# The three waves of weighted sums of an attention quad, issued back to back in its middle slot

## The diff under test

In each quad the three calls of `weighted`, one in each slot, are replaced by three calls in a row in the slot `r` = 1. The wait for the values of a new batch element moves from slot 3 to slot 4, where their first use now stands.

```diff
@@ -1085,10 +1085,11 @@
                             project_values()
                     if k is not None:
                         scores_for_maxima(k + 1, k + 3)
-                    if slot == 3 and parity == 0:
+                    if slot == 4 and parity == 0:
                         tally.wait(v_ready, tally.n["v_ready"])
-                    if quad > 0 or has["finish"]:
-                        weighted((quad - 1) % NQUAD, r)
+                    if r == 1 and (quad > 0 or has["finish"]):
+                        for part in range(3):
+                            weighted((quad - 1) % NQUAD, part)
                     if k is not None:
                         scores_for_maxima(k + 3, k + 4)
                     if has["prepare"] and slot == 8:
```

## The program it belongs to

```python
def _L0_xattn_ref(inp1, inp2, Wq, bq, Wk, bk, Wv, bv, rescale_with_score):
    q = (einsum('bld,ed->ble', inp1, Wq) + bq).reshape(b, l1, 16, 16)
    k = (einsum('bmd,ed->bme', inp2, Wk) + bk).reshape(b, l2, 16, 16)
    v = (einsum('bmd,ed->bme', inp2, Wv) + bv).reshape(b, l2, 16, 16)
    s = softmax(einsum('blhd,bmhd->blmh', q, k) * SCALE, axis=2)
    res = einsum('blmh,bmhd->blhd', s, v)
    res = res / sqrt(sum(s * s, axis=2))[..., None]
    return res.reshape(b, l1, -1)

x = x + _L0_xattn_ref(_layernorm(x), ctx_1024, ...)   # x: (4, 1024, 256), ctx_1024: (4, 154, 256)
x = x + _L0_ffn_ref(_layernorm(x), ...)               # 8 experts, each takes its top 1024 tokens
```

## Where the time went without the edit

| what | value |
|---|---|
| time, median of 3 runs | 792.38 us (792.14 to 792.47) |
| the profiled execution's own time | 791.92 us |
| span of the profiled execution | 790.1 us |
| TensorE (PE) busy | 700.4 us, 89% of the span |
| VectorE (DVE) busy | 578.4 us, 73% |
| GpSimd (POOL) busy | 402.2 us, 51% |
| ScalarE (ACT) busy | 374.8 us, 47% |
| mean granted TensorE clock | 0.94 |
| drain after the last chunk's waves begins | 312.86 us into the span |

### One profiled run, no edit

The page is one execution under the profiler, slowest core; times in us unless marked ns, Lnnn a source line. Parts: engine busy times, 40 slices in busy tenths (PEclk is TensorE's granted clock), DMA queues, the critical chain, the costliest instruction groups (busy, mean ns, idle before and its releaser), DMA issues.

```text
span 790.1 us, 13863 instructions
## 1 busy us (share of the span) xinstructions
PE 700.4 (89%) x4466; PEld 502.2 (64%) x4466; DVE 578.4 (73%) x1282; ACT 374.8 (47%) x723; POOL 402.2 (51%) x435
## 2 busy tenths in 40 slices
PE   4689999899989989520698999999999999999996
PEld 3344445445544533320478889798897988979896
DVE  4856887878887876568597694976949769497662
ACT  3267587677757667454152351523515235152430
POOL 1045585657656576121517628276382763827415
PEclk9589999999999999755799999999999999999999
DMA  8562464458343560410104525245252452524303
GB/s 220 131 152 81 109 173 116 120 132 217 85 116 80 157 213 1 134 60 0 54 1 120 100 81 75 66 119 100 80 74 66 119 100 80 74 65 120 47 9 45
DMA packets 58693, 76.88 MB, mean 97 GB/s; under 512 B 7168, under 2 KB 46080, under 8 KB 58624
## 3 DMA queue, kind: packets, MB, share of 16 engines
q1 hardware_dynamic: 46368, 59.64, 27.7%
q0 software_dynamic: 12288, 16.79, 12.7%
HBM read 38.12 MB, written 16.78 MB: 69 GB/s over the span
## 4 chain that ended last, share of the span: by engine, by line
PE 75%; DVE 13%; issue 5%; POOL 3%; ACT 2%; DMA 1%; SPq 0%; DVEq 0%; POOLq 0%; ACTq 0%
PE bank L1214 23%; PE bank L1198 23%; PE bank L951 5%; PE bank L970 5%; PE bank L984 3%; PE bank L988 3%; PE bank L935 3%; PE bank L993 2%; DVE copies L1495 2%; PE bank L922 2%; DVE maxes L1321 2%; PE bank L1177 2%; PE bank L1008 1%; POOL res L1724 1%; DVE kst L1287 1%
## 5 line engine op out<-in xcount | busy, mean ns | idle before, releaser
L1214 PE MATMUL bank<-w2s,hid 128*128 128x256 f32 x1536 | 192.9, 285 | 6.5 <-issue 6.5
L1214 PEld LDWEIGHTS bank<-w2s,hid 128*128 128x128 f32 x1536 | 186.5, 192 | 9.6 <-issue 9.5
L1198 PE MATMUL bank<-xt,w1s 128*128 128x512 f32 x768 | 187.2, 398 | 1.7 <-DVE xt L1633 1.7
L1715 POOL TENSOR_TENSOR sq<-ex 128x512 f32<-128x512 f32 x128 | 138.7, 1100 | 89.6 <-ACT ex L700 89.2
L1198 PEld LDWEIGHTS bank<-xt,w1s 128*128 128x128 f32 x768 | 141.7, 188 | 32.7 <-issue 1.9
L868 ACT ACTIVATE hact<-bank,b1c 128x512 f32<-128x512 f32 x128 | 88.2, 689 | 112.0 <-DVE hid L1649 57.7
L1321 DVE TENSOR_REDUCE maxes<-bank 128x3 f32<-128x462 f32 (+1 forms) x192 | 102.1, 581 | 26.1 <-PE bank L951 25.5
L1793 POOL TENSOR_TENSOR carrier<-carrier 128x1 f32<-128x1 f32 x72 | 36.5, 507 | 158.4 <-DVE tok_next L1610 118.3
L1813 POOL DMA_INDIRECT out_dram<-y,tok_now x64 | 100.0, 1562 | 13.8 <-issue 11.2
L1649 DVE TENSOR_TENSOR hid<-hact,hid 128x512 fp32r<-128x512 f32 x128 | 94.4, 738 | 1.2
L700 ACT ACTIVATE ex<-bank 128x512 f32<-128x512 f32 x128 | 72.6, 592 | 29.2 <-PE bank L970 28.8
(11 more groups left out here) (167 smaller groups left out, 886.2 us busy)
## 6 DMA issues: line engine op xcount, KB each, us to landing
qs<-qhi SPq DMA_DIRECT2D x64, 128.0 KB, 2.5
w1raw<-w_dram SPq DMA_DIRECT2D x8, 1024.0 KB, 8.0
w2raw<-w_dram SPq DMA_DIRECT2D x8, 1024.0 KB, 5.5
ks<-kst SPq DMA_DIRECT2D x96, 48.0 KB, 1.9
xc<-x_dram SPq DMA_DIRECT2D x8, 512.0 KB, 3.9
qs<-qlo SPq DMA_DIRECT2D x32, 128.0 KB, 2.5
xr<-x_dram SPq DMA_DIRECT2D x8, 512.0 KB, 5.5
out_dram<-x SPq DMA_DIRECT2D x8, 512.0 KB, 5.6
```

The lines of the kernel that those rows point to most:

```text
L1198: last = pe.matmul(HIDB[k % 4][:, :], w1s[a][:, at:at + P], xt[b][:, d, h * CT:(h + 1) * CT], start=(i == 0 and d == 0), stop=(i == 2 and ...
L1214: last = pe.matmul(YB[n % 2][:, 0:D], hid[a][:, m, n * P:(n + 1) * P], w2s[b][:, m * D:(m + 1) * D], start=(m == 0 and i == 0), stop=(m == ...
L1715: pool.tensor_tensor(sq[:, (quad % 2) * 4 + 2 * i + part, :], e, e, ALU.mult)\
```

## Timing with the edit

The edit cost 2.0% of the run time.

| | before | after |
|---|---|---|
| time, median | 792.42 us (4 runs, 792.14 to 794.86) | 809.22 us (4 runs, 808.56 to 810.90) |
| ratio, 95% interval | | 1.0196 (1.0169 to 1.0222) |
| span of the profiled execution | 790.1 us | 807.7 us |
| start of the first wave in the drain | 312.86 us | 330.75 us |

The change made the kernel slower by 16.8 us. All of it arises in attention: when the drain begins, the profiled execution is already 330.75 - 312.86 = 17.9 us behind, where the whole spans differ by 17.6 us.

The account below looks back on a forecast made before the run. The prediction took TensorE to set the pace in attention. Its terms, 10 + 5.6 + 3 - 7 = 11.6 us slower, gave about 804 us; it predicted 803.5 us, 8 times in 10 between 792 and 815 us.

Parts of the forecast that it names:

- TensorE sets the pace in attention: Attention, 35 to 312 us: TensorE idles only about 15 us, so the change pays only by making its work shorter.
- Two joints: In each of 31 quads, waves standing back to back save 0.11 us at each of two places, about 7 us.
- Chunk boundaries cost 2.5 us each: Slots 9 to 11 and 0, 1: without filler waves ScalarE runs dry, then sets the pace; 2.5 us a boundary.
- Three of seven boundaries cost nothing: TensorE already waits there for VectorE's maxima, 5.5 us in three waits, which swallows the loss; four boundaries are left, 10 us.
- Slots 2 to 8 cost 0.4 us a quad: Three maxima banks nearly bridge the bunching there; 0.4 us for each of 14 quads, 5.6 us.
- The last chunk costs 3 us: The last chunk of attention has no maxima work and adds about 3 us.
- The rival: Idle slots do not appear and joints save their full 7 us, ending at 785 us; faster by over 0.2%: chance 0.13.

## Review

### Why the kernel became slower, and where the prediction was right and wrong

The main cause: each wave of weighted sums (eight matmuls in the profile, 1.00 us) stood between two pairs of score groups and gave TensorE something to do while ScalarE emptied the two score banks with exponentials. With all three waves of a quad in its middle slot, TensorE waits in the slots that have none: 2.33 us in four waits at one chunk boundary, where one wait of 0.28 us stood before. ScalarE in turn stands idle for 1.62 us during the three waves. A chunk of tokens has twelve slots, 0 to 11; in slots 2 to 7 TensorE also computes scores for the maxima of the next chunk, which VectorE reduces. The stretch from slot 8 of a chunk to slot 1 of the next has none of these. Six such stretches lost 16.8 us net of the savings in them (the timed loss of the whole change is also 16.8 us, by chance); all other stretches together added 1.1 us. Bunching only the waves of slots 9 to 2 cost 11.4 us in a timed run, bunching only the others 8.6 us. With every exponential cut to half its columns in both kernels, the loss from bunching fell from 16.8 to 9.3 us, and its part in those six stretches from 16.8 to 8.1 us (behind attention the two kernels differ by 3.1 us the other way, unexplained). So the time of the exponentials is shown to be a cause. Its share is not: TensorE also waited 7.3 us for VectorE just ahead of these stretches in that kernel, against 1.2 us with whole exponentials, and ScalarE could catch up meanwhile. That the remaining waits come from ScalarE's other work is read from the traces alone: they are for `xn` and `xnT`, the normalised input of the next chunk and its transpose, and for exponentials queued behind ScalarE's copies.

The prediction was 803.5 us with a range of 792 to 815 us, 11 us slower; 809.2 us were measured, 16.8 us slower. Point by point:

- *TensorE sets the pace in attention, so the waves pay or cost only through TensorE's own time.* Right. Its busy time stayed at 700.4 us in all, and from 35 us to the end of the last chunk its idle time rose by 16.4 us, of 17.9 us lost.
- *Two joints (places where one wave follows another) in each of 31 quads save 0.11 us each, about 7 us.* Right in kind, a little small. Three waves took 2.72 us instead of 3.00 us at the boundary read, so 0.28 us a quad and, if all quads are like it, 8.7 us in all. The matmuls of a wave stand in the profile as 128*32, those of the scores as 128*128. From one wave to the next it was 0.89 and 0.85 us, from the last wave to the scores 0.98 us, nearly the 1.00 us of a lone wave. The Trainium skill, "TensorEngine Tiling (Array Packing)", Key Properties, says that changing the tiling mode, and not just the tile, drains TensorE; the trace agrees, as the time shrinks only where a wave follows a wave.
- *Chunk boundaries cost 2.5 us each, as ScalarE runs dry and then sets the pace.* Right mechanism, too small a size. Six boundaries lost 16.8 us net, 2.8 us each; with the 0.28 us put back that the one bunch in each of these stretches saves, it is 3.1 us each. The forecast had reckoned with slots 11, 0 and 1 and not with slot 9: with its wave gone TensorE waited 1.07 us ahead of slot 10. Emptying only the first slot of each quad, slots 9 and 0 in these stretches, lost 8.9 us there, emptying only the third 5.9 us.
- *Three of seven boundaries cost nothing, because TensorE waits there for VectorE's maxima anyway.* This step failed. The row said 5.5 us in three waits; two are of 2.6 us and one of 0.3 us, and the small one is in the first chunk. So only two boundaries could give something back. Behind each, the stretch to slot 8 was shorter by 3.1 us than before: the wait shrank from 2.63 to 1.15 us, and the clock no longer fell behind it. That these 6.3 us come near the 7.5 us which the prediction took off for three boundaries is luck, as a part of them is the clock, which the prediction did not have. A price for the clock is 1.4 us: in one run two stretches had the same wait of 2.83 us, and the one in which the granted clock stayed at 1.00 was shorter by that much.
- *Slots 2 to 8 cost 0.4 us a quad, 5.6 us for 14 quads.* Too small. The five chunks without a long wait have ten of these quads, 4.0 us by the forecast. Their stretches from slot 1 to slot 8 lost 4.7 us net; with 0.28 us put back for each of the 14 bunches in them, it is 8.6 us.
- *The last chunk costs 3 us.* The last boundary and the last chunk together lost 2.5 us net, 3.9 us with the savings of five bunches put back, against 5.5 us forecast before savings.
- *The rival, that no idle slots appear and the joints pay in full, 785 us.* It fell: the kernel became slower, and TensorE's waits for exponentials alone came to 11.8 us.

Two further runs show what may be given back. With waves 1 and 2 joined and only the third slot emptied, the kernel took 808.3 us, nearly as long as with the whole change. With waves 0 and 1 joined and only the first slot emptied it took 800.5 us, although this one loses more in the stretches from slot 8 to slot 1. The traces give the reason: it matters whether TensorE alone is late or VectorE too. Take the first of the two places with a long wait, and count from the transposes of the maxima in slot 8. With the first slot emptied, VectorE begins its maxima 20.4 us after them, as before the change, while TensorE comes 1.5 us later, so the wait shrinks to 1.16 us and the clock stays up. With the third slot emptied VectorE begins 0.7 us later itself (21.1 us after them), TensorE comes 0.5 us later, and the wait stays, at 2.86 us, with a granted clock of 0.67 behind it. Why VectorE begins later there was not tried.

### What to carry to other kernels

Work without a deadline that stands between two uses of a short ring of banks (two banks here) is not overhead to be gathered; it covers the time in which the other engine empties the banks. Joining such pieces saved 0.28 us a quad here and opened 2.33 us of waits at one boundary. Before moving filler, list for each slot that loses it what the next instruction waits for, and how long that takes on the engine that gives it; and split a total such as "5.5 us in 3 waits" into its single waits before calling any loss absorbed.

### What the runs showed of the hardware

- A wait can bring on a second loss behind it, the fall of the granted clock: 1.4 us here, between two stretches of one run that have the same single wait. After waits of TensorE of 2.63 and 2.86 us the granted clock was 0.69 and 0.67 over the next 5 us, a mixture of its levels of 1.2 and 2.4 GHz, and eight transposes took 1.91 us; after waits of 1.15 and 1.16 us they took 1.04 us, and the clock stayed at 1.00 in the window read. After two waits of 2.83 us in one run it stayed at 1.00 once and was 0.72 once, so the length of the wait alone did not decide. The Trainium skill, "TensorE: Matmul & The Clock Gate", What's actually happening, has an idle TensorE at 1.2 GHz and a busy one at 2.4 GHz; the trace agrees in so far as each of these falls came right behind a wait, and it shows one wait of 2.83 us without a fall.
- Gathering matmuls is no gain by itself. The Trainium skill, "Perfetto Trace Analysis", Matmul Optimizations, calls it important that matmuls execute back to back in batches, because the engine scales its power with utilization. Here the batch of three waves made the waves 9% shorter and the kernel 2.0% longer, with a mean granted clock of 0.94 before and 0.95 after; the measurement decides.
- Relief in one place may cost in another: with exponentials of half the columns and nothing else of the schedule changed, the kernel became 6.4 us slower, and TensorE's waits for VectorE's maxima rose from 5.5 to 7.8 us. The rest of that loss stays open.
- A short operation of VectorE can last over four times as long beside one of GpSimd. The last step of the maxima took 0.23 us before; with exponentials of half the columns it began after a square of GpSimd had begun, and it took 0.98 us or more in all seven chunks. So a change to ScalarE alone can slow VectorE, through the time at which GpSimd works.
